# Top-k threshold search: two corrections and sixteen candidates in place of four and eight

**Profile.** One profiled execution on the slowest core, in us unless ns is written; L12 is line 12 of the kernel. 1 busy time (PEld: TensorE's weight loads), 2 busy tenths in 40 slices (PEclk: granted clock), 3 DMA queues, 4 the chain that ended last, 5 costly groups with the idle time before them and its releaser, 6 DMA issues.

```text
span 264.8 us, 3896 instructions
## 1 busy us (share of the span) xinstructions
PE 210.0 (79%) x1364; PEld 123.8 (47%) x1364; DVE 184.9 (70%) x325; ACT 148.2 (56%) x230; POOL 149.5 (56%) x266
## 2 busy tenths in 40 slices
PE   6899997844999989786699198889498898478850
PEld 2556664313545456222487054444135575366540
DVE  2269986997387647798945829873909787739763
ACT  4488779960576841595600001585895978694110
POOL 6027778450000699402422903499698698878885
PEclk9999999995799999999689959999779999889996
DMA  5999200000000000000000000000000000000101
GB/s 132 392 371 380 80 1 1 2 2 0 0 2 2 0 2 0 0 0 0 2 1 0 0 2 0 0 1 2 0 0 1 1 2 0 20 20 2 42 23 56
DMA packets 6676, 10.25 MB, mean 39 GB/s; under 512 B 640, under 2 KB 5504, under 8 KB 6528
## 3 DMA queue, kind: packets, MB, share of 16 engines
q1 hardware_dynamic: 6656, 9.99, 10.9%
HBM read 8.94 MB, written 1.05 MB: 38 GB/s over the span
## 4 chain that ended last, share of the span: by engine, by line
PE 34%; POOL 27%; DVE 18%; issue 8%; ACT 8%; DMA 3%; SPq 1%; POOLq 0%; ACTq 0%; DVEq 0%
POOL ne L549 7%; PE banks L1267 5%; PE banks L1315 5%; PE banks L1236 3%; PE banks L1441 3%; POOL nt L551 3%; PE banks L1347 3%; POOL rs L430 3%; DMA xs<-in_x 3%; PE banks L1299 3%; PE banks L1271 2%; ACT stacks L726 2%; POOL xb L524 2%; POOL xb L519 2%; POOL late L581 2%
## 5 line engine op out<-in xcount | busy, mean ns | idle before, releaser
L767 ACT ACTIVATE early<-vaug,nt 128x1024 bf16<-128x1024 f32 x40 | 45.7, 1144 | 14.7 <-POOL nt L551 7.9
L1236 PE MATMUL banks<-ident_h 128*128 128x512 f16 x178 | 48.7, 414 | 3.5 <-DVE ident_h L806 2.2
L669 ACT ACTIVATE probs<-banks,nbound 128x1024 f32<-128x1024 f32 x32 | 34.3, 1122 | 17.0 <-PE banks L1299 16.7
L1236 PEld LDWEIGHTS banks<-ident_h 128*128 128x128 f16 x178 | 18.1, 107 | 24.0 <-issue 6.6
L1568 PE MATMUL banks<-wfin,probs 128*128 128x256 f32 x96 | 23.6, 403 | 4.1 <-ACT probs L775 4.1
L1568 PEld LDWEIGHTS banks<-wfin,probs 128*128 128x128 f32 x96 | 18.9, 202 | 7.3 <-issue 3.2
L549 POOL TENSOR_SCALAR ne<-signs,na,nb 128x1 f32<-128x1 f32 x32 | 19.4, 608 | 1.7 <-ACT early L767 1.6
L1315 PE MATMUL banks<-probs,vaug 128*32 128x256 f32 x256 | 18.0, 401 | 0.2 <-ACT probs L669 0.2
L1267 PE MATMUL banks<-wqkv,xnT 128*128 128x512 f32 x32 | 15.4, 603 | 1.3 <-ACT xnT L634 1.3
L1299 PE MATMUL banks<-stacks 64*128 64x256 f16 x128 | 13.2, 285 | 2.6 <-ACT probs L669 1.4
L1125 DVE SCALAR_TENSOR_TENSOR w1s<-vaug,tpos 128x1024 f32<-128x1024 f32 x8 | 10.2, 1280 | 7.0 <-POOL tpos L556 7.0
(11 more groups left out here) (214 smaller groups left out, 522.0 us busy)
## 6 DMA issues: line engine op xcount, KB each, us to landing
row<-in_rows SPq DMA_DIRECT2D x1, 1536.0 KB, 10.8
xs<-in_x SPq DMA_DIRECT2D x4, 256.0 KB, 7.4
w1s<-in_w SPq DMA_DIRECT2D x1, 1024.0 KB, 12.8
w2s<-in_w SPq DMA_DIRECT2D x1, 1024.0 KB, 9.8
wsyn<-in_wsyn_t SPq DMA_DIRECT2D x1, 1024.0 KB, 11.4
wfin<-in_wout_t SPq DMA_DIRECT2D x1, 1024.0 KB, 13.8
out_x<-late SPq DMA_DIRECT2D x8, 128.0 KB, 1.7
wqkv<-in_w_qkv SPq DMA_DIRECT2D x1, 768.0 KB, 7.0
```

Of the source, the lines that this page charges most:

```text
L669: nc.scalar.activation(probs[:, u % 4, :], pairs[u % 2][:, :], ACT.Exp, bias=nbound[:, 0:1], scale=DH ** -0.5 / QK_SCALE ** 2).then_inc(ex ...
L767: nc.scalar.activation(junk[len(counts) % 2], zp[:, t % 4, :], ACT.Sign, bias=nt[:, t, i:i + 1], accum_out=signs[:, t, i:i + 1]).then_inc( ...
L1236: nc.tensor.matmul(bank(bk), ident_h[:, :], ident_h[:, :].unsqueeze(1).broadcast_to([P, 4, P]), start=True, stop=True)
```

**Starting point.**

| what | value |
|---|---|
| time, median of 3 runs | 265.34 us (264.55 to 266.07) |
| time and span of the profiled execution | span 264.8 us; its own time is not listed apart from the three runs |
| busy: PE / DVE / ACT / POOL | 210.0 / 184.9 / 148.2 / 149.5 us |
| first last threshold on hand, its mask starts on DVE (L1125) | 185.39 us |
| masks of the first tile of batches 0, 1, 2, 3 start | 185.39, 202.59, 219.72, 238.18 us |
| kept values of batches 0, 1, 2, 3 begin to be written (L1168) | 198.60, 210.95, 228.02, 247.41 us |
| `last_stats` of the last tile, L1189 to the end of L1192 | 257.36 to 258.52 us |
| chain that ended last, by engine | PE 34%; POOL 27%; DVE 18%; issue 8%; ACT 8%; DMA 3% |

**Task.**

```python
z = x_flat @ ternary_quant(W_syn).T + b_syn          # 1024 tokens x 1024
k = max(1, int(N * (1.0 - TARGET_SPARSITY)))         # N = 1024, k = 102
topv, _ = jax.lax.top_k(z, k)
thresh = topv[:, -1:]
hidden = jnp.where(z >= thresh, jax.nn.relu(z), 0.0)
out = hidden @ ternary_quant(W_out).T + b_out
return layernorm(x + out, gamma, beta)
```

**Patch.** Two corrections (with factors 0.9 and 0.7) replace four, so each tile is counted three times instead of five; each correction is one GpSimd instruction, since the sign of the guess and its constant terms are folded into precomputed columns. The aim is 8.5 ranks above the wanted one instead of 4.5. VectorE takes the eight largest of each quarter of the masked row, and of these 32 the sixteen largest in two steps with a `match_replace` between them; a further test makes sure that no quarter's eighth value lies above the threshold. ScalarE moves all the transposes of batches 0 to 2 whole, after the last counts of the next batch, and VectorE moves none. The flag is read in a function of its own (`flag_row`), with one tile's `last_stats` before it and the other's between it and the branch.

```diff
-NEWTON = (1.0, 0.8, 0.6, 0.4)
-AIM = TOPK - 4.5
+NEWTON = (0.9, 0.7)
+PARTS = 4
+RANKS = 16
+AIM = TOPK - 8.5
...
             def guess0(t):
                 pool.wait_ge(z_relu, t + 1)
-                pool.tensor_scalar(nt[:, t, 0:1], zsum[:, t:t + 1], -START, 0.0, ALU.mult, ALU.add).then_inc(guess[0], 1)
-                step(pool.tensor_scalar(na[:, t, :], newton_c[:, :], zsum[:, t:t + 1], 1.0, ALU.mult, ALU.mult))
-                pool.tensor_scalar(nb[:, t, :], na[:, t, :], float(HID - 2 * AIM), 0.0, ALU.mult, ALU.add)
+                pool.tensor_scalar(nv[:, t, :], newton_c[:, :], zsum[:, t:t + 1], 1.0, ALU.mult,
+                                   ALU.mult).then_inc(guess[0], 1)
+                pool.wait_ge(guess[0], t + 1)
...
+            def newton0(t):
+                pool.wait_ge(counted[0], t + 1)
+                pool.tensor_scalar(t1[:, t:t + 1], signs[:, t, 0:1], nv[:, t, 1:2], nv[:, t, 2:3], ALU.mult,
+                                   ALU.add).then_inc(guess[1], 1)
+            def newton0_next(t):
+                pool.wait_ge(guess[1], t + 1)
+                step(pool.tensor_tensor(c1[:, t:t + 1], t1[:, t:t + 1], nv[:, t, 4:5], ALU.add))
+            def newton1(t):
+                pool.wait_ge(counted[1], t + 1)
+                pool.tensor_scalar(t2[:, t:t + 1], signs[:, t, 1:2], nv[:, t, 3:4], c1[:, t:t + 1], ALU.mult,
+                                   ALU.add).then_inc(guess[2], 1)
...
# GpSimd, in the loop over batches (the four rounds of newton before)
+                if b < B:
+                    newton0(one)
+                    newton0_next(one)
+                    x2_gain(one)
+                    newton0(two)
+                    newton0_next(two)
+                    x2_bias(one)
+                if b == 0:
+                    x2_split(2)
+                if b >= 3:
+                    final_rstd(last)
+                    final_hat(last)
+                if b < B:
+                    newton1(one)
+                    x2_gain(two)
+                    newton1(two)
+                    x2_bias(two)
+                if b >= 3:
+                    final_gain(last)
+                    final(last)
...
# ScalarE
             def move_hT(t):
...
-                n = 512 if t < T - TPB - 1 else 1024
-                nc.scalar.activation(hT[:, t % 2, 0:n], hidden_banks(t)[:, 0:n], ACT.Copy).then_inc(hT_act, 1)
+                nc.scalar.activation(hT[:, t % 2, :], hidden_banks(t)[:, :], ACT.Copy).then_inc(hT_act, 1)
...
-                    if 2 <= b <= B and i == 0:
-                        move_hT(TPB * (b - 2) + 1)
+                if 1 <= b < B:
+                    move_hT(TPB * (b - 1))
+                    move_hT(TPB * (b - 1) + 1)
...
# VectorE
-            def eight_below(t):
+            def candidates(t):
                 z = zp[:, t % 4, :]
...
                 step(dve.scalar_tensor_tensor(out=below, in0=z, scalar=t2[:, t:t + 1], in1=z, op0=ALU.is_le,
                                               op1=ALU.mult))
-                step(dve.max(m8[:, t, :], below))
-                step(dve.tensor_scalar(clear[:, t:t + 1], m8[:, t, 0:1], tpos[:, t:t + 1], None, ALU.is_lt))
+                n = HID // PARTS
+                for q in range(PARTS):
+                    ins = dve.max(cand[:, q, :], below[:, n * q:n * q + n])
+                step(ins)
+                dve.tensor_reduce(eighth[:, t:t + 1], cand[:, :, 7], AX.X, ALU.max)
+                step(dve.max(top[:, t, 0:8], cand[:, :, :]))
+                step(dve.match_replace(cand[:, :, :], top[:, t, 0:8], cand[:, :, :], 0.0))
+                dve.max(top[:, t, 8:16], cand[:, :, :])
+                step(dve.tensor_scalar(clear[:, t:t + 1], top[:, t, 0:1], t2[:, t:t + 1], None, ALU.is_lt))
             def threshold(t):
...
+                step(dve.scalar_tensor_tensor(out=j16, in0=ranks[:, :], scalar=sign_sum, in1=top[:, t, :],
+                                              op0=ALU.is_equal, op1=ALU.mult, accum_out=thresh[:, t:t + 1]))
+                step(dve.scalar_tensor_tensor(out=sure[:, t:t + 1], in0=eighth[:, t:t + 1], scalar=thresh[:, t:t + 1],
+                                              in1=clear[:, t:t + 1], op0=ALU.is_le, op1=ALU.mult))
+                dve.scalar_tensor_tensor(out=j16b, in0=ranks[:, :], scalar=sign_sum,
+                                         in1=sure[:, t:t + 1].broadcast_to([P, RANKS]), op0=ALU.is_equal, op1=ALU.mult,
                                          accum_out=found[:, t:t + 1]).then_inc(thresh_found, 1)
...
# VectorE, in the loop over batches
                 if b < B:
-                    eight_below(one)
+                    candidates(one)
                     threshold(one)
                 if b == 0:
                     x2_low(3)
-                if 1 <= b < B - 1:
-                    move_hT(last)
                 if b < B:
-                    eight_below(two)
+                    candidates(two)
                     threshold(two)
-                if b == B - 1:
+                if b >= 1:
                     last_stats(done)
+                if b < B:
+                    flag_row(b)
+                if b >= 1:
+                    last_stats(last)
                 if b < B:
                     any_row(b)
                     keep(one)
                     keep(two)
-                if 1 <= b < B - 1:
-                    last_stats(done)
-                if b < B - 1:
-                    move_hT(one)
-                if b == B:
-                    last_stats(done)
-                if b >= 1:
-                    last_stats(last)
...
# TensorE
-            def wait_moved(t):
-                if t < T - TPB - 1:
-                    pe.wait_ge(hT_dve, t + 1)
-                if t % TPB:
-                    pe.wait_ge(hT_act, t // TPB + 1)
...
             def last_product(t):
-                wait_moved(t)
+                pe.wait_ge(hT_act, t + 1)
```

More of the change, by code:

```diff
@@ L57 @@
                     ("ln_gamma", D), ("ln_beta", D), ("rms_w", D), ("query", D), ("b_syn", HID)])
-NEWTON = (1.0, 0.8, 0.6, 0.4)
-AIM = TOPK - 4.5
-START = 1.2816 / 0.3989 / HID
-STEP = 1.0 / 0.3989 / HID / (HID * 0.1755)
+NEWTON = (0.9, 0.7)
+PARTS = 4
+RANKS = 16
+AIM = TOPK - 8.5
+START = 1.33274 / 0.39894 / HID
+STEP = 1.0 / 0.39894 / HID / (HID * 0.16414)
 WARM_FOUND = (10, 0, 12, 0)
@@ L105, in build @@
         block_of = sb("block_of", [P, P // BLK_TOKENS])
-        rank8 = sb("rank8", [P, 8])
-        newton_c = sb("newton_c", [P, len(NEWTON)])
+        ranks = sb("ranks", [P, RANKS])
+        newton_c = sb("newton_c", [P, 5])
         sel3 = sb("sel3", [96, P], BF16)
@@ L235, in build @@
         zsum = sb("zsum", [P, T])
[L236 to L239, removed]
+        nv = sb("nv", [P, T, 5])
+        t1 = sb("t1", [P, T])
+        c1 = sb("c1", [P, T])
+        t2 = sb("t2", [P, T])
         signs = sb("signs", [P, T, len(NEWTON) + 1])
[L241 to L244, removed]
+        top = early[:, 1, 0:T * RANKS].rearrange("p (t n) -> p t n", t=T)
+        cand = early[:, 1, T * RANKS:T * RANKS + 8 * PARTS].rearrange("p (q n) -> p q n", q=PARTS)
+        j16, j16b = [early[:, 1, 2 * T * RANKS + RANKS * j:2 * T * RANKS + RANKS * (j + 1)] for j in range(2)]
+        eighth = sb("eighth", [P, T])
         clear = sb("clear", [P, T])
+        sure = sb("sure", [P, T])
         thresh = sb("thresh", [P, T])
@@ L371, in build @@
         hT_act = sem("hT_act")
-        hT_dve = sem("hT_dve")
         hT_head = sem("hT_head")
@@ L442, in _ @@
             pool.memset(round_col[:, :], ROUND)
[L443 to L446, removed]
+            for j in range(RANKS):
+                pool.memset(ranks[:, j:j + 1], float(HID - 2 * (TOPK - j - 1)))
+            miss = HID / 2 - AIM
+            for j, v in enumerate((START, -0.5 * NEWTON[0] * STEP, START + NEWTON[0] * STEP * miss,
+                                   -0.5 * NEWTON[1] * STEP, NEWTON[1] * STEP * miss)):
+                pool.memset(newton_c[:, j:j + 1], v)
             step(pool.memset(sel3[:, :], 0.0))
@@ L766, in count @@
                 counts.append((counted[i], t + 1))
-                nc.scalar.activation(junk[len(counts) % 2], zp[:, t % 4, :], ACT.Sign, bias=nt[:, t, i:i + 1],
+                at = (nv[:, t, 0:1], t1[:, t:t + 1], t2[:, t:t + 1])[i]
+                nc.scalar.activation(junk[len(counts) % 2], zp[:, t % 4, :], ACT.Sign, bias=at, scale=-1.0,
                                      accum_out=signs[:, t, i:i + 1]).then_inc(counted[i], 1)
@@ L1118, in _ @@
             dve.tensor_copy(tfin_h, tfin[:, :, :]).then_inc(tern_ready, 1)
-            def eight_below(t):
+            def candidates(t):
                 z = zp[:, t % 4, :]
-                dve.wait_ge(guess[len(NEWTON)], t + 1)
-                step(dve.scalar_tensor_tensor(out=below, in0=z, scalar=tpos[:, t:t + 1], in1=z, op0=ALU.is_le,
+                dve.wait_ge(guess[2], t + 1)
```

(23 more changed lines are left out.)

**Effect.** New time over old: 1.0147, so slower.

| | before | changed |
|---|---|---|
| median time | 265.7 us | 270.06 us |
| ratio to before | | 1.0147 (95% interval 1.0091 to 1.0203) |
| profiled execution: its time / its span | - / 264.8 us | 269.84 / 267.9 us |
| first mask of batch 0 (span time) | 185.39 | 184.08 |
| kept values of batch 0, 1, 2, 3 start | 198.60, 210.95, 228.02, 247.41 | 196.34, 214.41, 236.16, 252.12 |

One of the changed kernel's four executions (274.46 us) and some executions of later kernels ran in a slower state of the chip, so every ratio is taken from fast executions alone while the medians are of all, and the two need not agree. By the ratio the changed kernel is slower by 1.5%, about 3.9 us.

The account below looks back on a forecast made before the run. VectorE was to become the limit at 15 us a batch, with new waits in batches 1 and 2. First mask at 181.2, batch 3 keeping at 245.2 and a tail a microsecond shorter gave 262.3 us, 80% range 256.0 to 267.5.

Parts of the forecast that it names:

- the wait in batch 2: VectorE wants the odd tile's statistics before branching and keeping, their product starting after the flag: 3.6 us, 5.4 at low clock.
- the first mask: Start of batch 0's masks on VectorE: fewer counts and shorter corrections were to move it from 185.4 to 181.2 us.
- the limit moves to VectorE: Top-k stretch: with tile search at 4.6 us, VectorE was to need 15 us a batch and become the limit.
- The old search: VectorE's search of one tile in the kernel before, put at about 3.5 us.
- batch 0 and batch 3: Batch 0 was to keep at 192.5 us (198.6 before), batch 3 at 245.2 instead of 247.4, without waiting for its threshold.
- The sum: First mask at 181.2 us, batches 0 to 3 keeping at 192.5, 211.4, 230.2 and 245.2, and a shorter tail: 262.3 us.
- The tail: After batch 3's kept values: another microsecond gained, since GpSimd's backlog, which held the last statistics 1.63 us, starts sooner.
- The named way to slower: Both new waits at low clock and 5.2 us of tile work on VectorE: about 270 us; slower by over 0.5%: 0.19.

**Why the prediction was wrong.**

**The main cause of the measured outcome** is that VectorE, in the changed kernel, takes the odd tile's statistics between reading the flag and writing the kept values. The product that they need shares a PSUM bank with the success count, so it may start only once the flag is read, and the kept values that TensorE needs next come only after them. In the trace VectorE waits 3.88 us there in batch 1 and 6.37 us in batch 2. With the statistics put back behind the kept values, and all else of the change in place, the kernel took 260.74 us and was 2.3% faster than before (ratio 0.9767) instead of 1.5% slower, some 10 us less; with this order put into the old kernel and nothing else of the change, that one became 1.9% slower (270.2 us, ratio 1.0192). The sixteen candidates are a second cost that by itself exceeds the loss: with the search for eight back (and its result left incomplete) the ratio was 0.9903, about 6.5 us less. The order is called the main cause because it is worth more and because it alone slows the old kernel; sixteen candidates were not put into the old kernel alone. Nearly all of the second cost was in the forecast's sum; of the first, about 3 us were missing.

Two steps of the prediction failed, by 2.9 us each: the wait in batch 2, and the first mask.

**The first failed step: the new wait in batch 2, right in kind, too small in size.** The prediction found the wait and gave it 3.6 us in each of batches 1 and 2, 5.4 at a low clock. The product ran at 3.69 us both times and batch 1 went a little better than forecast (18.1 us from keep to keep, 18.9 expected). Batch 2 took 21.75 us instead of 18.8. The wait had been sized from TensorE's product alone. The statistics of tile 3 (the odd tile of batch 1, taken in batch 2's turn) also need the buffer that GpSimd frees on finishing tile 1, and in GpSimd's program that work stands behind the corrections of batch 3. Those wait for ScalarE's relu, and ScalarE for the moves of batch 1's transposes, which follow the kept values of batch 1. ScalarE's timeline of the changed kernel has the move of tile 3's transposes (L783) and the relu behind it (L766):

```profile
221.59 1.02 ACT L783 ACTIVATE probs<-banks 128x1024 f32<-128x1024 f32 x1 [3.11 <-PE banks L1547]
222.51 1.02 ACT L766 ACTIVATE vaug<-banks 128x1024 f32<-128x1024 f32 x1
```

And GpSimd's, from its wait for ScalarE (L766) to the end of tile 1 (L589):

```profile
223.72 0.27 POOL L546 TENSOR_SCALAR nv<-newton_c,zsum 128x5 f32<-128x5 f32 x1 [7.44 <-ACT vaug L766]
...
228.84 0.19 POOL L431 TENSOR_SCALAR ve<-mv 128x1 f32<-128x1 f32 x1
...
230.67 0.34 POOL L564 TENSOR_SCALAR t<-signs,nv,c 128x1 f32<-128x1 f32 x1
...
233.47 0.72 POOL L589 TENSOR_TENSOR late<-late,wsyn 128x256 f32<-128x256 f32 x1
```

GpSimd idled 7.44 us with tile 1's statistics long on hand (taken from 212.56 us on), and finished that tile at 234.19. With the buffer freed at GpSimd's normalization the 6.37 us became 3.88, and the kernel took 267.31 us (ratio 1.0025). The wait of batch 1 is only part of why GpSimd was late: with the statistics behind the kept values, batch 1 kept 4.2 us earlier after the first mask, yet tile 1 was finished only 2.5 us earlier. In that trace one GpSimd correction of 0.34 us took 2.35 us beside VectorE's writing of the kept values; what else held GpSimd back was not tried apart.

**The second failed step: the first mask at 181.2 us.** It came at 184.08. The prediction took VectorE's work ahead of the mask as fixed. That work is released by GpSimd's split of x2 (a copy of the block's input in f16, from which VectorE forms the remainder), which the change put behind both tiles' first corrections, a gain step and a bias step. The split in the kernel before, then the split and VectorE's wait for it in the changed kernel:

```profile
173.70 0.62 POOL L531 TENSOR_SCALAR w1q<-wemb 128x512 f16<-128x512 f32 x1
...
176.18 0.62 POOL L535 TENSOR_SCALAR w1q<-wemb 128x512 f16<-128x512 f32 x1
176.84 0.69 DVE L1103 TENSOR_TENSOR w2q<-wemb,w1q 128x512 f16<-128x512 f32 x1 [3.53 <-POOL w1q L535]
```

The split put back to its place alone brought the first mask to 182.22 us and the kernel to 267.34 us (ratio 1.0012). Of the 1.0 us still missing, most is in VectorE instructions that took longer there (1.21 us for one of 0.69, 1.63 for a cast of 1.26).

**Right: the limit moves to VectorE.** The prediction said that VectorE would set the pace at 4.6 us of search a tile, and no mask waited for a threshold any more. Five of the eight tiles took 4.37 to 4.40 us; the other three, in which a mask or a small instruction ran long, took 4.71, 4.93 and 5.28, so the mean was 4.6. The old search was put at 3.5 us; undisturbed it was 3.13, so the sixteen candidates cost 1.24 us a tile.

**Too small: batch 0 and batch 3.** From first mask to kept values 11.3 us were forecast and 12.26 measured, from the kept values of batch 2 to those of batch 3 15.0 and 15.96. Of this the trace shows masks of 1.75 and 1.74 us against 1.28, while GpSimd was busy, a small instruction (L1152) of 0.56 and 0.66 us against 0.22, and 1.54 us from flag to kept values in batch 0 against 1.0 forecast.

**The sum.** The kept values of batch 3 were forecast at 245.2 us and started at 252.12. The 6.9 us are: first mask 2.9, batch 0 1.0, batch 1 -0.8, batch 2 2.9, batch 3 1.0. The tail was forecast a microsecond shorter than the 17.4 us of before and was 1.6 shorter. The named way to slower gave about 270 us, which is near the measured time by luck: its terms were a search of 5.2 us a tile and products at the low clock. One tile of eight took that long, and the products behind the flags of batches 1 and 2 ran in 3.69 us each.

**What to carry to other kernels.**

On an engine with a fixed order, place each instruction by when its input is ready, and keep what other engines wait for ahead of what nobody needs yet: here one group of small statistics ahead of the kept values made TensorE and VectorE take turns and cost 10 us, more than the 6 us by which the rest of the change is faster than the kernel before. When a wait is sized, list everything that its instruction waits for, the buffer that must come free too, and follow each through the queue of the engine that frees it. A shorter chain pays only until the next engine is full: here the cheaper rounds were paid for with 1.24 us a tile on the engine that then set the pace.

**What the runs showed of the hardware.**

- Four MAX8 over 256 elements took 1.41 us together, one over 1024 took 1.23 us. Quartering a row for more candidates is cheap; the small instructions behind it cost more (4.37 us for a tile's whole search against 3.13).
- Some GpSimd instructions stretched while VectorE ran long fp32 instructions with two inputs. The same split of x2 took 0.62 us at 176.18 us and 2.65 us at 180.42, when VectorE's 2.93 us instruction at 179.67 was under way, in the changed kernel:

```profile
176.18 0.62 POOL L535 TENSOR_SCALAR w1q<-wemb 128x512 f16<-128x512 f32 x1
...
180.42 2.65 POOL L535 TENSOR_SCALAR w1q<-wemb 128x512 f16<-128x512 f32 x1
```

  The Trainium skill, page "SBUF — State Buffer", section "SBUF: two separate sides", says that VectorE with two SBUF inputs, or in a two-port mode, and GpSimd lock one port pair against each other for a whole instruction. By that rule the trace agrees: 180.42 + 2.65 = 183.07, half a microsecond past the end of VectorE's instruction at 182.60, which is about the 0.62 us that the split takes undisturbed. But the GpSimd instruction just ahead, which the trace puts at 179.72 us, 0.05 us behind the start of VectorE's, took 0.72 us as it does elsewhere: which of the two engines gets through first can't be read from start times so close.
- After pauses of 3.23 and 5.71 us TensorE's next eight transposes took 1.67 and 1.97 us, against 1.04 where it had stayed busy. The mean granted clock was 0.77 of the upper level from 230 to 245 us in the changed kernel, 0.89 in the kernel before. The length of the pause alone doesn't tell the clock behind it: with the statistics put back behind the kept values, the transposes took 1.06 us after a pause of 2.68 us; with the split of x2 and the statistics' buffer changed as well, they took 1.94 us after 2.66 us (granted clock 0.50).
